# One lo part in eight of the similarity stage made by VectorE in place of GpSimd, out of a PSUM bank

## The chip, the cores and the metric

The kernel runs on one core of a Trainium2 chip. The metric is the device time of one execution in microseconds (us), the median of several runs. The engines are called as the profile calls them: PE is TensorE's matmul, PEld its weight load, DVE is VectorE, ACT is ScalarE, POOL is GpSimd, SP is SyncE.

## The reference

The input x has 64 batches of 128 steps by 512 nodes. A layer norm over the nodes and a relu give h; the nodes are then compared by cosine over the steps of a batch, the similarities are summed over the batches, the 153 largest of each row are kept, and the normalised graph mixes the projected h. The part that matters here is `mean_sim`.

```python
h = jnp.maximum(_layernorm(x, axis=-1), 0.0)
xn = jnp.transpose(h, (2, 0, 1))
x_norm = xn / jnp.maximum(jnp.linalg.norm(xn, axis=-1, keepdims=True), 1e-12)
mean_sim = jnp.einsum('nbl,mbl->nm', x_norm, x_norm) / B
_, idx = jax.lax.top_k(mean_sim, k + 1)
...
xw = jnp.einsum('nbl,lo->nbo', xn, weight)
out = jnp.einsum('sd,sbl->dbl', An, xw) + bias
x = x + _L0_gnn_ref(h, adj, L0_gnn_bias)
```

## The kernel before

The kernel has three stages. The first, to about 156 us, reads x once, normalises it and sums the 512x512 Gram matrix of the unit vectors of all 64 batches in PSUM (`gram` and `cross`). The second, to about 200 us, finds the largest entries and builds the graph while PE projects the batches. The third reads x again, mixes and stores.

In the first stage the 64 batches go in 32 groups of G = 2 (j = 0 and 1), one iteration i of `first_half` per group on every engine, software-pipelined: at iteration i DVE takes the statistics of group i+1 (`bn_stats`, L510) and runs a Newton step for the inverse norms (L488 to L501), ACT makes relu and squares of group i-1 (L369, L377), POOL the lo part of those squares (L317), and PE sums the squares of group i-2 (L917, L918). For group i-4, PE broadcasts the inverse norms over the partitions into PSUM, `bank[j]`, by eight matmuls (L899, four for each j); DVE multiplies h by that bank into the ring `wide` (`unit_vectors`, L526); ACT rounds `wide` to float16 (`hi_part`, L383); POOL subtracts that from `wide` and so makes the lo part (L322). `parts` holds both. One iteration later PE adds the group's products hi·hi, hi·lo and lo·hi to the Gram matrix (`gram_step`, L937 to L944).

PE's order within an iteration is: broadcast of j = 0 and of j = 1 for group i-4, then for each j the sum of squares of group i-2 and the Gram step of group i-5. A broadcast waits for `inv_ready` (DVE's Newton step of the iteration before) and for `wide_ready` (DVE has read the bank of the group before). A Gram step waits for `lo_ready` alone, which POOL raises.

DVE's order within an iteration is: the variance and the clamped sums (L532, L538), `bn_stats` of j = 0, the Newton reciprocal (L488, which waits for ACT's root, L389), `bn_stats` of j = 1, then the unit vectors of both j between the Newton steps, the shift (L568) and `bn_aggr` (L578). POOL's order is: lo of the squares j = 0, lo part j = 0, lo of the squares j = 1, lo part j = 1.

Iterations in the middle are hardware loops (`Fori`) whose body is four iterations long: PE's covers i = 5 to 8, 9 to 12 and so on, seven passes; DVE's i = 6 to 9 and so on, six passes. The other iterations are unrolled.

Of the kernel before, what the change touches and what calls it, by code (L numbers as in the profile page):

```python
# [19 lines left out]
def adaptive_gcn_block(nc: bass.Bass, x: bass.AP, adj: bass.AP, bias: bass.AP, out: bass.AP):  # L20
# [6 lines left out]
    ALU = mybir.AluOpType  # L27
# [6 lines left out]
    G = 2  # L34
# [33 lines left out]
    with ctx:  # L68
# [96 lines left out]
        bank = [pb("bank0"), pb("bank1")]  # L165
        norm_scale = cross[:, 2 * P:4 * P].rearrange("p (b c) -> p b c", c=NC)

        last_bank, halves = (own_bank, bank[0]), (slice(0, N // 2), slice(N // 2, N))

        def project_bank(b):  # L170
# [26 lines left out]
        wide_ready = sem("wide_ready")  # L197
        hi_ready = sem("hi_ready")
        lo_ready = sem("lo_ready")
        dve_step = sem("dve_step")  # L200
        norm_scaled = sem("norm_scaled")
        gram_done = sem("gram_done")
# [97 lines left out]
        def _(pool):  # L300
# [8 lines left out]
            def first_half(q, i):  # L309
                for j in range(G):  # L310
                    if 0 <= i - 1 < NG:

                        k = ((i - 1) * G + j) % 4
                        pool.wait_ge(square_ready, (q - 1) * G + j + 1)
                        if i - 1 >= 2:
                            pool.wait_ge(summed, (q - 1) * G - 3 + j)
                        nc.gpsimd.tensor_tensor(squares_lo[:, k], squares[:, k], upper_half(squares, k),  # L317
                                                ALU.subtract).then_inc(square_split[j], 1)
                    if 0 <= i - 4 < NG:
                        b, k = (q - 4) * G + j, ((i - 4) * G + j) % 4  # L320
                        pool.wait_ge(hi_ready, b + 1)
                        nc.gpsimd.tensor_tensor(parts[:, b, 1, :], wide[:, k], parts[:, b, 0, :],  # L322
                                                ALU.subtract).then_inc(lo_ready, 1)
# [32 lines left out]
        def _(act):  # L356
# [4 lines left out]
            def first_half(q, i):  # L361
# [18 lines left out]
                def hi_part(j):  # L380
                    b = (q - 4) * G + j
                    act.wait_ge(wide_ready, b + 1)
                    nc.scalar.activation(parts[:, b, 0, :], wide[:, ((i - 4) * G + j) % 4],  # L383
                                         ACT.Copy).then_inc(hi_ready, 1)

                new, old = 0 <= i - 1 < NG, 0 <= i - 4 < NG
                def take_root():
# [95 lines left out]
        def _(dve):  # L483
# [29 lines left out]

                return (q - i % NS) * (16 // NS) + (16 if i % NS else 0)

            def first_half(q, i):
                var_cols = slice(G * NC, NQ)
                newton = rsqrt_newton(power[:, q], root[:, i % 2], first_guess, inv_t, inv[:, i % NS],
                                      (newton_a, newton_b, newton_c), q + 1)

                def unit_vectors(j):
                    b, u = (q - 4) * G + j, (i - 4) % NS
                    dve.wait_ge(bcast_ready, b + 1)
                    if i - 4 >= 2:
                        dve.wait_ge(lo_ready, b - 3)
                    nc.vector.scalar_tensor_tensor(out=wide[:, (u * G + j) % 4], in0=h_ring[:, u, j], scalar=XN_SCALE,  # L526
                                                   in1=bank[j][:], op0=ALU.mult, op1=ALU.mult).then_inc(wide_ready, 1)

                live = i < NG + LEAD
                if i < NG:  # L530
# [14 lines left out]
                    unit_vectors(1)  # L545
                if not first and i + 1 < NG:
                    bn_stats(q + 1, i + 1, 0)
                if live:
                    dve.wait_ge(root_ready, q + 1)
                    newton[0]()  # L550
# [40 lines left out]
            last.then_inc(mean_ready, 1)  # L591
            for q in range(6):
                first_half(q, q)
            with dve.Fori(6, 27, 4) as q:
                for i in range(6, 10):
                    first_half(q + (i - 6), i)
            for q in range(30, NG):
                first_half(q, q)
            dve.wait_ge(s_w_in, 32)
# [282 lines left out]
        def _(pe):  # L882
# [3 lines left out]
                nc.tensor.matmul(t[:], zeros[:, 0:P], zeros[:], start=True, stop=False, skip_group_check=True)  # L886
            pe.wait_ge(s_const, 2)

            def first_half(q, i):
                def broadcast(j):  # L890

                    b, r = (q - 4) * G + j, (i - 1) % NS
                    if j == 0:
                        pe.wait_ge(inv_ready, q)
                    if i - 4 >= 1:
                        pe.wait_ge(wide_ready, b - 1)
                    for c in range(NC):
                        k = j * NC + c
                        last = nc.tensor.matmul(bank[j][:, c * P:(c + 1) * P], inv[:, r, k:k + 1].to_broadcast([P, P]),  # L899
                                                ident[:], is_transpose=True, start=True, stop=True)  # L900
                    last.then_inc(bcast_ready, 1)
# [22 lines left out]
                for j in range(G):  # L924
                    if 0 <= i - 2 < NG:
                        sum_squares(j)
                    if i < 5:
                        add_zeros(8 if i == 4 and j == 1 else 4 if i == 4 else 3)
                    if 0 <= i - 5 < NG:
                        gram_step((q - 5) * G + j, i - 5 == NG - 1 and j == G - 1)  # L930

            def gram_step(b, final):
                pe.wait_ge(lo_ready, b + 1)
                for i in range(NC):
                    own = slice(i * P, (i + 1) * P)
                    hi_i, lo_i = parts[:, b, 0, own], parts[:, b, 1, own]
# [16 lines left out]

            for q in range(2, 5):
                first_half(q, q)
            with pe.Fori(5, 30, 4) as q:
                for i in range(5, 9):
                    first_half(q + (i - 5), i)
            for q in range(33, NG + 4):
                first_half(q, q)  # L960

# [123 lines left out]
```

## Time and profile before

| what | value |
|---|---|
| median of 3 runs | 370.02 us (369.93 to 371.03) |
| the profiled execution, its own time | 371.68 us |
| its span, first to last instruction | 369.9 us |
| PE busy | 355.8 us (96%) |
| PEld busy | 235.9 us (64%) |
| DVE, ACT busy | 244.6 us (66%), 239.0 us (65%) |
| POOL busy | 214.8 us (58%) |
| lo parts of the first stage on POOL (L322) | 64 of 1168 ns mean, 74.5 us |
| chain that ended last | PE 93%, DMA 2%, ACT 2%, DVE 2%, issue 1% |

A busy share is a mean over the stages: POOL's 58% is nearly 100% in the first stage and under half in the others. The profile models the ends of matmuls, so PE's load is read from the starts of its instructions. A row of the timeline has the start, the duration, the engine, the line and what is written from what; in brackets stands the idle time before and what ended it. "issue" is idle time for which the profile shows no other engine.

### The profile page before, as it was taken

The numbers are of one execution on the slowest core, as the hardware profiler recorded it, in microseconds if no ns is written. First come the engines' busy times: TensorE is split into PE (matmuls) and PEld (weight loads), VectorE is DVE, ScalarE is ACT, GpSimd is POOL, SyncE is SP. The second block draws the span as 40 slices with busy tenths as digits, with TensorE's granted clock in tenths as the row PEclk, the third lists the DMA queues.
The fourth block names the chain that finished last, engine by engine and source line by source line (L and its number), as shares of the span: only waits on it lengthen the run. The fifth ranks groups of instructions, "written<-read, shape, count | busy, mean of one in ns | idle before, by whom it ended". The sixth has DMA issues, their size and how long they took to land.

```text
span 369.9 us, 11104 instructions
## 1 busy us (share of the span) xinstructions
PE 355.8 (96%) x3290; PEld 235.9 (64%) x3290; DVE 244.6 (66%) x699; ACT 239.0 (65%) x402; POOL 214.8 (58%) x205
## 2 busy tenths in 40 slices
PE   2899999999999999999999999999999999999997
PEld 0478788787888788899997444444444444444444
DVE  5798888887888856799947545454555545455442
ACT  4889998898989893388889544444344443444440
POOL 1689999999999998310303534444453544444330
PEclk9999999999999999999999999999999999999999
DMA  7443433334333106000000366557665676556633
GB/s 227 148 146 116 136 147 114 113 113 144 130 123 113 57 16 214 2 2 4 2 4 2 114 217 191 198 189 227 202 198 190 204 225 197 197 182 220 225 115 113
DMA packets 26594, 50.64 MB, mean 137 GB/s; under 512 B 1744, under 2 KB 2128, under 8 KB 26576
## 3 DMA queue, kind: packets, MB, share of 16 engines
q1 hardware_dynamic: 26576, 50.40, 41.8%
q8 instruction: 11, 0.18, 0.2%
q14 instruction: 7, 0.06, 0.1%
HBM read 33.62 MB, written 16.78 MB: 136 GB/s over the span
## 4 chain that ended last, share of the span: by engine, by line
PE 93%; DMA 2%; ACT 2%; DVE 2%; issue 1%; DVEq 0%
PE gram L1040 11%; PE gram L1041 11%; PE gram L1042 11%; PE gram L937 10%; PE bank L899 8%; PE gram L944 6%; PE gram L942 6%; PE cross L939 4%; PE own_bank L1041 4%; PE own_bank L1042 4%; PE own_bank L1040 4%; DMA x_ring<-in_x_dram 2%; PE bank L971 2%; PE bank L970 2%; PE bank L972 2%; PE small L918 2%
## 5 line engine op out<-in xcount | busy, mean ns | idle before, releaser
L342 POOL TENSOR_TENSOR parts<-wide,parts 128x512 f32 x64 | 74.0, 1159 | 100.7 <-ACT parts L426 100.7
L426 ACT ACTIVATE parts<-wide 128x512 f32 (+1 forms) x64 | 40.5, 633 | 84.4 <-DVE wide L843 84.4
L854 DVE SCALAR_TENSOR_TENSOR h_ring<-gram,out_scale,x_ring 128x512 f32<-128x512 f32 x48 | 36.0, 751 | 63.5 <-PE gram L1042 61.0
L322 POOL TENSOR_TENSOR parts<-wide,parts 128x512 f32 (+1 forms) x64 | 74.5, 1168 | 4.4 <-ACT parts L383 4.4
L937 PE MATMUL gram<-parts 128*128 (+4 forms) x256 | 76.1, 299 | 0.0
L317 POOL TENSOR_TENSOR squares_lo<-squares 128x512 f16<-128x512 f32 x64 | 67.0, 1047 | 10.8 <-ACT squares L377 10.8
L1040 PE MATMUL gram<-an_hi,parts 128*128 128x512 f16 x192 | 72.8, 379 | 0.5 <-ACT parts L422 0.5
L1042 PE MATMUL gram<-an_lo,parts 128*128 128x512 f16 x192 | 72.8, 379 | 0.0
L1041 PE MATMUL gram<-an_hi,parts 128*128 128x512 f16 x192 | 72.8, 379 | 0.0
L939 PE MATMUL cross<-parts 128*128 (+1 forms) x256 | 56.0, 219 | 0.0
L369 ACT ACTIVATE h_ring<-x_ring,shift,inv 128x512 f32<-128x512 f32 x64 | 51.2, 800 | 3.7 <-DVE shift L568 3.7
L944 PE MATMUL gram<-parts 128*128 (+3 forms) x192 | 52.3, 272 | 0.0
L942 PE MATMUL gram<-parts 128*128 (+3 forms) x192 | 52.2, 272 | 0.0
L383 ACT ACTIVATE parts<-wide 128x512 f32 (+1 forms) x64 | 39.8, 623 | 16.9 <-DVE wide L526 16.8
L526 DVE SCALAR_TENSOR_TENSOR wide<-h_ring,bank 128x512 f32<-128x512 f32 x64 | 43.3, 683 | 6.0 <-PE bank L899 6.0
L510 DVE BATCH_NORM_STATS2 stats<-x_ring 128x6 f32<-128x512 f32 x64 | 42.4, 664 | 2.5 <-DMA x_ring<-in_x_dram 2.5
L843 DVE TENSOR_TENSOR wide<-parts,cross 128x512 f32 (+1 forms) x64 | 43.2, 678 | 1.0 <-POOL parts L342 0.9
L377 ACT ACTIVATE squares<-h_ring 128x512 f32<-128x512 f32 x64 | 39.8, 623 | 0.4
L463 ACT ACTIVATE x_ring<-x_ring,bias_t 128x1024 f32<-128x1024 f32 x32 | 36.2, 1135 | 0.0
L899 PE MATMUL bank<-ident,inv 128*128 128x128 f32 x256 | 34.1, 277 | 1.5 <-issue 1.5
L1040 PEld LDWEIGHTS gram<-an_hi,parts 128*128 (+1 forms) x192 | 18.8, 98 | 23.2 <-issue 0.6
L1042 PEld LDWEIGHTS gram<-an_lo,parts 128*128 (+1 forms) x192 | 18.8, 98 | 22.6
(159 smaller groups left out, 697.3 us busy)
## 6 DMA issues: line engine op xcount, KB each, us to landing
x_ring<-in_x_dram SPq DMA_DIRECT2D x63, 512.0 KB, 4.0
out_dram<-h_ring SPq DMA_DIRECT2D x31, 512.0 KB, 3.0
x_ring<-in_x_dram SPq DMA_DIRECT2D x2, 256.0 KB, 2.8
out_dram<-h_ring SPq DMA_DIRECT2D x1, 256.0 KB, 2.0
out_dram<-h_ring SPq DMA_DIRECT2D x2, 128.0 KB, 1.7
w<-in_adj_dram SPq DMA_DIRECT2D x1, 64.0 KB, 5.2
bias_t<-in_L_gnn_bias_dram SPq DMA_DIRECT2D x1, 0.5 KB, 5.9
```

Source lines behind the costliest of these rows:

```text
L317: nc.gpsimd.tensor_tensor(squares_lo[:, k], squares[:, k], upper_half(squares, k), ALU.subtract).then_inc(square_split[j], 1)
L322: nc.gpsimd.tensor_tensor(parts[:, b, 1, :], wide[:, k], parts[:, b, 0, :], ALU.subtract).then_inc(lo_ready, 1)
L342: nc.gpsimd.tensor_tensor(parts[:, b, 1, :], wide[:, k], parts[:, b, 0, :], ALU.subtract).then_inc(xw_lo, 1)
L369: nc.scalar.activation(h_ring[:, u, j], x_ring[:, u, j], ACT.Relu, bias=shift[:, u, j:j + 1], scale=inv[:, u, G * NC + j:G * NC + j + 1]). ...
L899: last = nc.tensor.matmul(bank[j][:, c * P:(c + 1) * P], inv[:, r, k:k + 1].to_broadcast([P, P]), ident[:], is_transpose=True, start=True, ...
L937: nc.tensor.matmul(gram_row[i], hi_i, parts[:, b, 0, i * P:N], start=False, stop=final and i == NC - 1, skip_group_check=True)
L939: last = nc.tensor.matmul(cross[:, own], hi_i, lo_i, start=False, stop=final, skip_group_check=True)
L942: nc.tensor.matmul(gram_row[i][:, P:], hi_i, parts[:, b, 1, right], start=False, stop=False, skip_group_check=True)
L944: nc.tensor.matmul(gram_row[i][:, P:], lo_i, parts[:, b, 0, right], start=False, stop=final, skip_group_check=True)
L1040: nc.tensor.matmul(to[:, part], parts[:, b, 0, cols], an_hi[:, c, part], start=c == 0, stop=False)
L1041: nc.tensor.matmul(to[:, part], parts[:, b, 1, cols], an_hi[:, c, part], start=False, stop=False)
L1042: last = nc.tensor.matmul(to[:, part], parts[:, b, 0, cols], an_lo[:, c, part], start=False, stop=c == NC - 1)
```

## The change

For j = 1 of the groups g with g % 4 == 2 and g below 28 (2, 6, 10, 14, 18, 22 and 26: seven of 64 batches; "one in eight" is meant within the loops), DVE writes the unit vectors back into `bank[1]`, over the broadcast that it reads, instead of into `wide`. ACT reads that bank for the hi part. POOL leaves that lo part out. DVE makes it itself one iteration later (`split_unit_vectors`), between `bn_stats` of j = 0 and the Newton reciprocal, by a subtraction of hi from the bank, once ACT has raised `hi_ready`, and raises a new semaphore, `vector_lo_ready`. PE's Gram step of that batch waits for `vector_lo_ready`, and so does PE's next broadcast into `bank[1]`, that of the following group. The counts of `lo_ready` are renumbered, and DVE's and PE's loops count passes p instead of iterations q.

```diff
@@ -165,6 +165,14 @@
         bank = [pb("bank0"), pb("bank1")]
         norm_scale = cross[:, 2 * P:4 * P].rearrange("p (b c) -> p b c", c=NC)
 
+        def on_vector(g, j):
+
+            return j == 1 and g % 4 == 2 and g < NG - 4
+
+        def split_before(g, j):
+
+            return sum(not on_vector(k, m) for k in range(g + 1) for m in range(G) if (k, m) < (g, j))
+
         last_bank, halves = (own_bank, bank[0]), (slice(0, N // 2), slice(N // 2, N))
 
         def project_bank(b):
@@ -197,6 +205,7 @@
         wide_ready = sem("wide_ready")
         hi_ready = sem("hi_ready")
         lo_ready = sem("lo_ready")
+        vector_lo_ready = sem("vector_lo_ready")
         dve_step = sem("dve_step")
         norm_scaled = sem("norm_scaled")
         gram_done = sem("gram_done")
@@ -316,7 +325,7 @@
                             pool.wait_ge(summed, (q - 1) * G - 3 + j)
                         nc.gpsimd.tensor_tensor(squares_lo[:, k], squares[:, k], upper_half(squares, k),
                                                 ALU.subtract).then_inc(square_split[j], 1)
-                    if 0 <= i - 4 < NG:
+                    if 0 <= i - 4 < NG and not on_vector(i - 4, j):
                         b, k = (q - 4) * G + j, ((i - 4) * G + j) % 4
                         pool.wait_ge(hi_ready, b + 1)
                         nc.gpsimd.tensor_tensor(parts[:, b, 1, :], wide[:, k], parts[:, b, 0, :],
@@ -380,8 +389,8 @@
                 def hi_part(j):
                     b = (q - 4) * G + j
                     act.wait_ge(wide_ready, b + 1)
-                    nc.scalar.activation(parts[:, b, 0, :], wide[:, ((i - 4) * G + j) % 4],
-                                         ACT.Copy).then_inc(hi_ready, 1)
+                    of = bank[j][:] if on_vector(i - 4, j) else wide[:, ((i - 4) * G + j) % 4]
+                    nc.scalar.activation(parts[:, b, 0, :], of, ACT.Copy).then_inc(hi_ready, 1)
 
                 new, old = 0 <= i - 1 < NG, 0 <= i - 4 < NG
                 def take_root():
@@ -513,18 +522,32 @@
 
                 return (q - i % NS) * (16 // NS) + (16 if i % NS else 0)
 
-            def first_half(q, i):
+            def first_half(q, i, p=None):
                 var_cols = slice(G * NC, NQ)
+
+                def split_count(g, j):
+
+                    here = split_before(g, j)
+                    return here if p is None else p * (4 * G - 1) + here
                 newton = rsqrt_newton(power[:, q], root[:, i % 2], first_guess, inv_t, inv[:, i % NS],
                                       (newton_a, newton_b, newton_c), q + 1)
 
                 def unit_vectors(j):
                     b, u = (q - 4) * G + j, (i - 4) % NS
                     dve.wait_ge(bcast_ready, b + 1)
-                    if i - 4 >= 2:
-                        dve.wait_ge(lo_ready, b - 3)
-                    nc.vector.scalar_tensor_tensor(out=wide[:, (u * G + j) % 4], in0=h_ring[:, u, j], scalar=XN_SCALE,
+                    to = wide[:, (u * G + j) % 4]
+                    if on_vector(i - 4, j):
+                        to = bank[j][:]
+                    elif i - 4 >= 2:
+                        dve.wait_ge(lo_ready, split_count(i - 6, j) + (not on_vector(i - 6, j)))
+                    nc.vector.scalar_tensor_tensor(out=to, in0=h_ring[:, u, j], scalar=XN_SCALE,
                                                    in1=bank[j][:], op0=ALU.mult, op1=ALU.mult).then_inc(wide_ready, 1)
+
+                def split_unit_vectors():
+                    b = (q - 5) * G + 1
+                    dve.wait_ge(hi_ready, b + 1)
+                    nc.vector.tensor_tensor(parts[:, b, 1, :], bank[1][:], parts[:, b, 0, :],
+                                            ALU.subtract).then_inc(vector_lo_ready, 1)
 
                 live = i < NG + LEAD
                 if i < NG:
@@ -545,6 +568,8 @@
                     unit_vectors(1)
                 if not first and i + 1 < NG:
                     bn_stats(q + 1, i + 1, 0)
+                if i >= 5 and on_vector(i - 5, 1):
+                    split_unit_vectors()
                 if live:
                     dve.wait_ge(root_ready, q + 1)
                     newton[0]()
@@ -591,9 +616,9 @@
             last.then_inc(mean_ready, 1)
             for q in range(6):
                 first_half(q, q)
-            with dve.Fori(6, 27, 4) as q:
+            with dve.Fori(0, 6) as p:
                 for i in range(6, 10):
-                    first_half(q + (i - 6), i)
+                    first_half(p * 4 + i, i, p)
             for q in range(30, NG):
                 first_half(q, q)
             dve.wait_ge(s_w_in, 32)
@@ -886,7 +911,7 @@
                 nc.tensor.matmul(t[:], zeros[:, 0:P], zeros[:], start=True, stop=False, skip_group_check=True)
             pe.wait_ge(s_const, 2)
 
-            def first_half(q, i):
+            def first_half(q, i, p=0):
                 def broadcast(j):
 
                     b, r = (q - 4) * G + j, (i - 1) % NS
@@ -894,6 +919,8 @@
                         pe.wait_ge(inv_ready, q)
                     if i - 4 >= 1:
                         pe.wait_ge(wide_ready, b - 1)
+                        if on_vector(i - 5, j):
+                            pe.wait_ge(vector_lo_ready, p + (i - 5) // 4 + 1)
                     for c in range(NC):
                         k = j * NC + c
                         last = nc.tensor.matmul(bank[j][:, c * P:(c + 1) * P], inv[:, r, k:k + 1].to_broadcast([P, P]),
@@ -927,10 +954,13 @@
                     if i < 5:
                         add_zeros(8 if i == 4 and j == 1 else 4 if i == 4 else 3)
                     if 0 <= i - 5 < NG:
-                        gram_step((q - 5) * G + j, i - 5 == NG - 1 and j == G - 1)
-
-            def gram_step(b, final):
-                pe.wait_ge(lo_ready, b + 1)
+                        gram_step((q - 5) * G + j, i - 5, j, p, i - 5 == NG - 1 and j == G - 1)
+
+            def gram_step(b, g, j, p, final):
+                if on_vector(g, j):
+                    pe.wait_ge(vector_lo_ready, p + g // 4 + 1)
+                else:
+                    pe.wait_ge(lo_ready, p * (4 * G - 1) + split_before(g, j) + 1)
                 for i in range(NC):
                     own = slice(i * P, (i + 1) * P)
                     hi_i, lo_i = parts[:, b, 0, own], parts[:, b, 1, own]
@@ -953,9 +983,9 @@
 
             for q in range(2, 5):
                 first_half(q, q)
-            with pe.Fori(5, 30, 4) as q:
+            with pe.Fori(0, 7) as p:
                 for i in range(5, 9):
-                    first_half(q + (i - 5), i)
+                    first_half(p * 4 + i, i, p)
             for q in range(33, NG + 4):
                 first_half(q, q)
 
```

On PE the piece is the start of the iteration that follows such a group, the third copy in PE's loop body (i = 7), before:

```order
L939 MATMUL cross<-parts 128x128
L896 ISA [waits inv_ready]
L899 MATMUL bank0<-ident,inv 128x128 [waits wide_ready]
L899 MATMUL bank0<-ident,inv 128x128 x3
L899 MATMUL bank1<-ident,inv 128x128 [waits wide_ready]
L899 MATMUL bank1<-ident,inv 128x128 x3
```

and in the changed kernel (L926 is the broadcast, L899 before):

```order
L969 MATMUL cross<-parts 128x128
L921 ISA [waits inv_ready]
L926 MATMUL bank0<-ident,inv 128x128 [waits wide_ready]
L926 MATMUL bank0<-ident,inv 128x128 x3
L923 REGISTER_ALU [waits wide_ready]
L926 MATMUL bank1<-ident,inv 128x128 [waits vector_lo_ready]
L926 MATMUL bank1<-ident,inv 128x128 x3
```

The second broadcast's first matmul now waits for `vector_lo_ready`, with `wide_ready` taken by a register instruction ahead of it.

On DVE the piece is the same iteration, from the clamp of the sums to the second `bn_stats`, before:

```order
L535 ISA
L538 ISA [waits summed]
L538 TENSOR_SCALAR power<-small 128x8
L509 REGISTER_ALU
L510 BN_STATS stats<-x_ring 128x6 [waits x_loaded0]
L488 RECIPROCAL own_bank<-root 128x10 [waits root_ready]
L510 BN_STATS stats<-x_ring 128x6
```

and in the changed kernel (L497 is the reciprocal, L519 `bn_stats`):

```order
L558 ISA
L561 ISA [waits summed]
L561 TENSOR_SCALAR power<-small 128x8
L518 REGISTER_ALU
L519 BN_STATS stats<-x_ring 128x6 [waits x_loaded0]
L549 ISA [waits hi_ready]
L549 TENSOR_TENSOR parts<-bank1,parts 128x512
L497 RECIPROCAL own_bank<-root 128x10 [waits root_ready]
L519 BN_STATS stats<-x_ring 128x6
```

A wait for `hi_ready` and a TENSOR_TENSOR of 128x512 stand between the first `bn_stats` and the reciprocal.

## Rows read from the trace of the kernel before

**Rows 1.** Busy time by stretch (us, instructions, then clock, DMA share, GB/s).
```profile
core 0: us, PE busy (x) PEld busy (x) DVE busy (x) ACT busy (x) POOL busy (x), PEclk, DMA share, GB/s
...
80.00:100.00 20.00, 19.76 (x246) 16.35 (x244) 16.83 (x60) 18.02 (x34) 20.00 (x19) 1.00 0.35 124
```

**Rows 2.** Timeline of POOL (start us, duration us, what), 78 to 97 us.
```profile
78.89 1.05 POOL L317 TENSOR_TENSOR squares_lo<-squares 128x512 f16<-128x512 f32 x1
...
95.80 1.05 POOL L317 TENSOR_TENSOR squares_lo<-squares 128x512 f16<-128x512 f32 x1
```

**Rows 3.** Timeline of PE, 93.6 to 98.7 us: one group of the steady stage.
```profile
93.63 1.04 PE L899 MATMUL bank<-ident,inv 128*128 128x128 f32 x8
94.50 0.17 PE L917 MATMUL small<-ones_hi,squares 128*128 128x1 bf16 x1
...
94.71 0.38 PE L937 MATMUL gram<-parts 128*128 x1
...
96.33 0.38 PE L937 MATMUL gram<-parts 128*128 x1
...
97.75 1.04 PE L899 MATMUL bank<-ident,inv 128*128 128x128 f32 x8
```

**Rows 4.** Waits of PE from 20 to 156 us: total us, times, longest.
```profile
PE bank L899 <- issue: 1.5, 6, 0.3
```

**Rows 5.** Chain that ended last, 80 to 108 us: start, us, what.
```profile
89.23 0.24 issue
89.47 1.08 PE bank L899 x8
...
106.37 1.08 PE bank L899 x8
```

**Rows 6.** Timeline of DVE, 93.6 to 99 us.
```profile
96.73 0.69 DVE L510 BATCH_NORM_STATS2 stats<-x_ring 128x6 f32<-128x512 f32 x1
97.68 0.22 DVE L488 RECIPROCAL own_bank<-root 128x10 f32<-128x10 f32 x1 [0.25 <-ACT root L389]
...
98.48 0.69 DVE L526 SCALAR_TENSOR_TENSOR wide<-h_ring,bank 128x512 f32<-128x512 f32 x1
```

**Rows 7.** Timeline of ACT, 93.6 to 99 us.
```profile
96.22 0.61 ACT L383 ACTIVATE parts<-wide 128x512 f32 x1
```

**Rows 8.** Groups by line and shape, DVE and ACT (count, busy us, mean ns).
```profile
L854 DVE SCALAR_TENSOR_TENSOR h_ring<-gram,out_scale,x_ring 128x512 f32<-128x512 f32 x48 | 36.0, 751 | 63.5 <-PE gram L1042 61.0 <-ACT x_ring L463 2.4
...
L828 DVE TENSOR_TENSOR an_lo<-sim,an_hi 128x512 f16<-128x512 f32 x4 | 2.8, 688 | 1.5 <-ACT an_hi L454 1.4
...
L383 ACT ACTIVATE parts<-wide 128x512 f32 x56 | 34.8, 622 | 10.2 <-DVE wide L526 10.2
L422 ACT ACTIVATE parts<-bank 128x512 f32<-128x512 f32 x34 | 20.1, 601 | 3.3 <-PE bank L972 1.7
```

**Rows 9.** Timeline of all engines, 29 to 30.8 us: group 3's broadcast.
```profile
29.15 0.61 ACT L383 ACTIVATE parts<-wide 128x512 f32 x1
...
29.67 0.69 DVE L510 BATCH_NORM_STATS2 stats<-x_ring 128x6 f32<-128x512 f32 x1
...
29.77 1.08 PE L899 MATMUL bank<-ident,inv 128*128 128x128 f32 x8
...
30.61 0.22 DVE L488 RECIPROCAL own_bank<-root 128x10 f32<-128x10 f32 x1 [0.24 <-ACT root L389]
30.69 0.17 PE L917 MATMUL small<-ones_hi,squares 128*128 128x1 bf16 x1
```

**Rows 10.** Timeline of DVE, 88.8 to 93.6 us: the first group of a loop pass.
```profile
90.24 0.69 DVE L526 SCALAR_TENSOR_TENSOR wide<-h_ring,bank 128x512 f32<-128x512 f32 x1 [0.42 <-PE bank L899]
90.84 0.16 DVE L497 TENSOR_TENSOR inv_t<-inv_t,own_bank 128x10 f32<-128x10 f32 x1
```

**Rows 11.** Timelines of DVE and PE at 14 us: a PE wait that DVE ends.
```profile
13.86 0.15 DVE L538 TENSOR_SCALAR power<-small 128x8 f32<-128x8 f32 x1
...
14.07 0.18 PE L917 MATMUL small<-ones_hi,squares 128*128 128x1 bf16 x1 [1.46 <-DVE power L538]
```

## The prediction

> **What bounds the kernel now.** I read the busy times by stretch first, because the change touches only the first stage. There POOL is busy all of the 20 us from 80 to 100, PE 19.76 of them, DVE 16.83 [rows 1]. Two engines look full, and the change unloads one of them. So the question is which one the other waits for.
>
> The timeline of POOL gives its pace: from the squares' lo part at 78.89 to the one at 95.80, 16 instructions without a gap, 16.91 us [rows 2]. That is 4.23 us a group of four instructions, so POOL never stops. The timeline of PE gives its own pace: broadcast at 93.63, first sum of squares at 94.50 (0.87 later), Gram step j = 0 at 94.71, Gram step j = 1 at 96.33 (1.62 later, sum of squares of j = 1 included), next broadcast at 97.75 (1.42 later) [rows 3]. That is 4.12 us a group, each piece starting where the one before has issued its last matmul. At the turn of the loop PE pauses: the chain has 0.24 us of "issue" ahead of the broadcast at 89.47, and from there to the same place a pass later, at 106.37, are 16.90 us [rows 5]. Three groups of 4.12 and one that holds the turn make that, about 0.4 us for the turn. So PE and POOL have the same pace, 16.9 us a pass, and the pace alone doesn't say who leads.
>
> The list of PE's waits says it: from 20 to 156 us there is one line, six times "issue" at the broadcast, 1.5 us in all, and none for POOL [rows 4]. The chain names no engine there either. I conclude that PE runs at its own pace from end to end of the stage, and that POOL, though full, delivers in time. What PE loses in this stage the end loses, since the Gram matrix ends it and PE carries 93% of the chain.
>
> **The change part by part.**
>
> *POOL loses seven instructions* (L322). Seven times a quarter of 4.23 us, 1.06 us each, are 7.4 us of POOL time. PE doesn't wait for POOL, so I cost this at nothing. The cover is PE's own stream; without it the gain would be bounded by PE's turns of the loop (first rival).
>
> *DVE gains seven subtractions.* The trace has none from PSUM to float16 beside an ACT result. The nearest is the same operation out of SBUF, L828, 688 ns; the upper bound is 751 ns, the 128x512 instruction with a PSUM operand on L854 [rows 8]. I take 0.69. Instructions overlap a little: the unit vectors at 90.24 last 0.69, to 90.93, and the next starts at 90.84, 0.09 earlier [rows 10]. In a middle iteration `bn_stats` at 96.73 ends at 97.42, so the subtraction starts at about 97.34. ACT's hi part, started at 96.22, ends at 96.83 [rows 7], so the wait for `hi_ready` costs nothing; behind it are DVE's reciprocal, the Newton steps and the next unit vectors. The subtraction ends at 98.03. The reciprocal, which starts at 97.68 after 0.25 of waiting for ACT's root [rows 6], moves to about 97.95: DVE falls back 0.27 us, and so do the unit vectors at 98.48. At the loop's turn DVE waits 0.42 us for the broadcast [rows 10], which takes that back once a pass, and there is one such group a pass. So DVE's load costs nothing by itself. Without that cover 0.27 us would add up each pass, 1.6 us over six.
>
> *Writing the bank and reading it.* The unit vectors go to PSUM in place of SBUF, and ACT reads PSUM: 601 ns from a bank on L422 against 622 from `wide` on L383 [rows 8]. I cost both at nothing; these are 0.02 us with 0.5 us of room before the subtraction.
>
> *PE gains a wait in the next broadcast of j = 1.* This is where the price lies. Behind it on PE are the two sums of squares and two Gram steps of that iteration; DVE's second unit vectors wait for it.
>
> In a middle iteration the broadcast starts at 97.75, and its eight matmuls take 0.87 us [rows 3], so the fifth starts at 98.19. The subtraction ends at 98.03. When DVE ended a PE wait, PE started 0.06 after it (13.86 + 0.15 = 14.01, then 14.07) [rows 11]. So PE could go on at 98.09, 0.10 before it wants to. That is little room, and PE may have to load weights anew after such a wait, so I put each of the five middle cases (g = 6 to 22) between 0 and 0.16 us (late by the 0.06 of the longer subtraction, plus 0.10 for the weights), and take 0.02, near the lower end where the row puts it. Five times 0.02 are 0.1 us. For g = 26 there is no `bn_stats` left in that iteration, so the subtraction comes earlier and costs nothing.
>
> The first case is g = 2, while the pipeline still fills and DVE is late against PE. The broadcast of group 3 starts at 29.77, the sum of squares behind it at 30.69, so the fifth matmul starts at about 30.23. But `bn_stats` of that iteration starts only at 29.67 and ends at 30.36; ACT's hi part has ended at 29.76 [rows 9]. The subtraction runs from 30.28 to 30.97, and PE goes on at 31.03, 0.80 us late. Nothing takes that back: PE has no wait behind it that could shrink. The bounds are 0.7 (a subtraction as short as 0.6) and 0.86 (0.751).
>
> *The loops' form.* PE's and DVE's register instructions stay the same in number to within one a pass, beside matmuls that are queued already: nothing.
>
> **The sum** is 0.80 + 0.1 = 0.9 us longer, with 0.7 to 1.7 from the bounds. The profiled execution took 371.68 us, with a span of 369.9 us; it would take 372.6. It lies 1.66 above the median of the runs shown, 370.02, so I predict the median: 370.02 + 0.9 = **370.9 us**, 0.24% more. A measurement of this kernel can't tell less than 0.3% (1.1 us) from no change.
>
> **Rivals.**
>
> *POOL leads and the turn of the loop is a wait for it.* Equal paces, 16.91 and 16.90 us a pass [rows 2, 5], would follow if each pause of PE at the turn were a hidden wait. Then POOL, relieved of 1.06 us a pass, would let PE go at 4.12 us a group: seven turns of 0.4 us less, 2.8 us, against the 0.9 of waits, so 368.1 us. For it speaks POOL's full row [rows 1]; against it that the pause stands at the turn alone, and that no wait for POOL is listed [rows 4]. I give it 0.07. The Trainium skill, "Perfetto Trace Analysis", section "Identifying the Most-Contended Engine", says to optimise the engine with the highest occupancy first, and to judge PE by its weight loads and not by its matmuls. By that rule POOL (20.00 of 20) and not PE (weight loads 16.35 of 20) [rows 1] is the one to relieve, and the result would be this rival's; the starts of PE's matmuls, which follow each other without room, disagree.
>
> *The subtraction is late every time.* DVE's 0.10 us of room in the middle iterations goes if DVE comes to such a group late by more than that, for instance because the 0.27 us of the last one isn't taken back at the turn. Then PE stops at `bank[1]` at all six loop groups: 0.80 + 5 x 0.3 = 2.3 us, 372.3 us. It decides from a subtraction that ends over 0.10 later against the broadcast than worked out. For it speaks how little 0.10 is; against it the 0.42 us in which DVE waits at each turn. I give it 0.20.
>
> *The stop at group 3 isn't there or is made up*, because DVE catches up earlier in the changed kernel; then the time is 370.0 us. The rows give no way for it: 0.07.
>
> **How the numbers follow.** The forecast gets 0.66, the late subtraction 0.20, POOL's lead 0.07, no effect 0.07. Within the forecast, 0.07 lie above 1.1 us. So slower has 0.20 + 0.07 = 0.27, the same 0.59 + 0.07 = 0.66, faster 0.07. The range leaves out POOL's lead below and the worst of the late case above: from 369.8, no effect with the scatter of a median, to 372.2.
>
> **What would show it.** After: PE has one long stop at the broadcast of group 3, about 0.8 us, ended by DVE's subtraction, and almost none at the later ones; POOL shows gaps in the first stage, waiting for ACT; the pass of PE's loop stays at 16.9 us; everything from 40 us on comes about 0.8 us later. Wrong would be a pass shorter than 16.8 us (POOL led) or one of 17.2 (late every time).

## Result and profile after

The changed kernel takes 368.81 us (median of 6 runs, 367.52 to 369.15) against 371.10 us of the kernel before on the same chip (6 runs, 369.93 to 371.51). The ratio is 0.9934, with a 95% interval of 0.9911 to 0.9957: 2.3 us faster, and well clear of 0.3%. The forecast of 370.9 us had the sign wrong; the time lies below its range.

The page of the kernel after begins like this; the second line gives the busy time of each engine, the last one the chain's shares. The profiled execution took 368.9 us.
```profile
span 367.1 us, 11089 instructions
...
PE 354.5 (97%) x3290; PEld 235.0 (64%) x3290; DVE 246.7 (67%) x706; ACT 238.8 (65%) x402; POOL 207.5 (57%) x198
...
PE 90%; DVE 5%; ACT 3%; issue 1%; DMA 1%; DVEq 0%; ACTq 0%
```
POOL has lost seven instructions (205 to 198) and DVE has gained seven (699 to 706), as the diff says. Busy times from 80 to 100 us after the change, in the columns of [rows 1]:
```profile
80.00:100.00 20.00, 20.00 (x256) 16.46 (x255) 17.51 (x65) 18.24 (x34) 18.79 (x19) 1.00 0.39 127
```
PE went from 19.76 of 20 us to 20.00, and POOL from 20.00 to 18.79. PE's list of waits from 20 to 156 us, which had six times "issue" before [rows 4], now has one line (total us, times, longest):
```profile
PE bank L926 <- DVE parts L549: 0.6, 1, 0.6
```
The chain, between 54 and 90 us (start, us, what), has no "issue" left:
```profile
55.01 0.88 PE bank L926 x8
...
59.12 0.88 PE bank L926 x8
...
63.24 0.88 PE bank L926 x8
...
67.36 0.88 PE bank L926 x8
...
71.48 0.88 PE bank L926 x8
```
From 55.01 to 71.48 are 16.47 us a pass, four groups of 4.12, where [rows 5] had 16.90. The turn of the loop costs nothing any more.

Where the time went is seen from the starts of the broadcasts. From group 1's to group 31's, PE took 126.55 us before (21.40 to 147.95) and 124.17 after (21.02 to 145.19): 2.38 us less, about the difference of the medians. The pauses at the seven turns (0.58 us at the first, about 0.4 at the next five, 0.16 at the last), with the 0.04 us beside each and what POOL's lo parts held up otherwise, came to 3.2 us more than what is left of them; one stop of 0.8 us is new. That stop is at group 3. The timeline of all engines there (start, duration, what, idle time before and what ended it):
```profile
29.27 0.64 PE L926 MATMUL bank<-ident,inv 128*128 128x128 f32 x4
...
29.78 0.67 DVE L549 TENSOR_TENSOR parts<-bank,parts 128x512 f32 x1
...
30.51 0.65 PE L926 MATMUL bank<-ident,inv 128*128 128x128 f32 x4 [0.60 <-DVE parts L549]
```
The fifth matmul starts 1.24 us after the first, elsewhere 0.44: 0.80 late. (The 0.60 counts from the modelled end of the fourth.) It starts 0.06 after the subtraction's end at 30.45.

### The profile page after: what moved, and what is told of

It is laid out like the page before. It is cut to its first block, busy times and chain, and to the rows that moved or that the text cites. A ratio compares the mean times of both kernels' runs of the same rounds, so it can differ in the third digit from the quotient of the medians.

```text
span 367.1 us, 11089 instructions
## 1 busy us (share of the span) xinstructions
PE 354.5 (97%) x3290; PEld 235.0 (64%) x3290; DVE 246.7 (67%) x706; ACT 238.8 (65%) x402; POOL 207.5 (57%) x198
## 4 chain that ended last, share of the span: by engine, by line
PE 90%; DVE 5%; ACT 3%; issue 1%; DMA 1%; DVEq 0%; ACTq 0%
PE gram L1070 11%; PE gram L1072 11%; PE gram L1071 11%; PE gram L967 9%; PE bank L926 7%; PE gram L972 5%; PE gram L974 5%; PE own_bank L1072 4%; PE own_bank L1070 4%; PE own_bank L1071 4%; PE cross L969 4%; PE bank L1002 2%; PE bank L1001 2%; PE bank L1000 2%; PE small L945 2%; PE gram L1000 1%
## 5 line engine op out<-in xcount | busy, mean ns | idle before, releaser
L435 ACT ACTIVATE parts<-wide 128x512 f32 (+1 forms) x64 | 40.5, 633 | 84.4 <-DVE wide L868 84.4
L331 POOL TENSOR_TENSOR parts<-wide,parts 128x512 f32 (+1 forms) x57 | 66.2, 1163 | 9.4 <-ACT parts L393 9.4
L393 ACT ACTIVATE parts<-wide 128x512 f32 (+1 forms) x57 | 35.5, 624 | 15.0 <-DVE wide L543 14.8
L519 DVE BATCH_NORM_STATS2 stats<-x_ring 128x6 f32<-128x512 f32 x64 | 42.3, 664 | 2.1 <-DMA x_ring<-in_x_dram 2.1
L543 DVE SCALAR_TENSOR_TENSOR wide<-h_ring,bank 128x512 f32<-128x512 f32 x57 | 38.5, 681 | 3.8 <-PE bank L926 3.8
L926 PE MATMUL bank<-ident,inv 128*128 128x128 f32 x256 | 34.1, 277 | 0.6 <-DVE parts L549 0.6
```

## The experiments

The question was why the turn lost its 0.4 us, and why no wait at the later groups took its place. The expectations below speak of these theories. **S**: PE's sequencer itself waits for POOL's lo part at each Gram step, unseen in the list of waits, and the turn costs something only where the sequencer gets on too late; so POOL sets the pace, and its relief is the gain. Its rival is that the loops' new form (`Fori(0, 7)` with counts worked out from `p`) or the place of the turn is what matters. **A**: DVE's ring has no room beyond what the change uses. Its rival is that DVE has room to spare, so that only the sum of its work matters little.

**The loop's form alone.** Against the changed kernel:
```diff
-            return j == 1 and g % 4 == 2 and g < NG - 4
+            return False
...
-                    return here if p is None else p * (4 * G - 1) + here
+                    return here if p is None else p * (4 * G) + here
```
with the same `4 * G` in PE's Gram step. 

> The changed kernel with no batch given to DVE: only the loops' form (passes p counted, wait values worked out from p) is left of the change. Theory S (POOL leads: PE's instruction stream waits for POOL's lo parts, so it reaches the turn of the loop without a lead, and the turn shows as a pause): nothing gained, the broadcasts of a pass 16.9 us apart with 0.4 us of pause at the turn, within 0.3% of the kernel before. Rival L (the new form makes the turn of the loop cheap): the pause is gone, 16.5 us a pass, 2.8 us or 0.8% faster than before.

Measured: 371.05 us against 371.06, ratio 1.001 (0.9992 to 1.0027), and PE's waits are those of [rows 4] again:
```profile
PE bank L926 <- issue: 1.5, 6, 0.4
```
The rewritten loops are worth nothing; the pause stands or falls with where the lo part is made.

**POOL loaded again.** As the changed kernel, but POOL makes a subtraction that nobody reads, in each iteration in which DVE took one off it:
```diff
+                        if 0 <= i - 4 < NG and on_vector(i - 4, j):
+                            nc.gpsimd.tensor_tensor(an_lo[:, 0], squares[:, k], upper_half(squares, k),
+                                                    ALU.subtract)
                         nc.gpsimd.tensor_tensor(squares_lo[:, k], squares[:, k], upper_half(squares, k),
```


> The changed kernel with one more POOL instruction in each pass, a second subtraction of the squares (about 1.05 us) into a tile that nobody reads then, in the iteration that lost its lo part. Theory S: POOL is full again, the pause at the turn is back (pass 16.9 us), and with the stop at group 3 the time is 2.5 to 3.2 us above the changed kernel, that is 0 to 0.3% above the kernel before. Rival L, or any gain that comes from DVE or PE alone: POOL's load doesn't matter, pass 16.5 us, the time of the changed kernel.

Measured: 370.44 us against 371.06, ratio 0.9979 (0.9963 to 0.9995): most of the gain is gone, though less than expected (0.2% below the kernel before, not 0 to 0.3% above). POOL's timeline from one of the added instructions to the next:
```profile
63.49 1.06 POOL L327 TENSOR_TENSOR an_lo<-squares 128x512 f16<-128x512 f32 x1
...
68.61 1.18 POOL L334 TENSOR_TENSOR parts<-wide,parts 128x512 f32 x1
...
80.31 1.07 POOL L327 TENSOR_TENSOR an_lo<-squares 128x512 f16<-128x512 f32 x1
```
and its chain:
```profile
71.89 1.08 PE bank L929 x8
...
88.57 0.13 issue
88.70 1.08 PE bank L929 x8
```
POOL's pass is 80.31 - 63.49 = 16.82 us, and PE's is 88.70 - 71.89 = 16.81. PE has no more work than in the changed kernel, yet it takes POOL's pace, pause at the turn included. That is S, and no property of DVE's part, which is still there. What is left of the gain has two sources in the trace: the added subtraction takes 1.06 us where the lo part took 1.17, so the pass is 16.81 us and not 16.90; and of the turns behind the stop at group 3 the first has no pause and the second 0.13 us.

**PE's loop written out.** In the kernel before:
```diff
-            with pe.Fori(5, 30, 4) as q:
-                for i in range(5, 9):
-                    first_half(q + (i - 5), i)
-            for q in range(33, NG + 4):
+            for q in range(5, NG + 4):
                 first_half(q, q)
```


> The kernel before with PE's first-stage loop written out, so that PE has no turn at all. Theory S: POOL still needs 4.23 us a group, so PE can't go faster: four groups in 16.9 us, no pause at a turn, but small ones at the Gram steps, waits for POOL; the time within 0.3% of the kernel before. Rival T (the turn is PE's own cost of 0.4 us and POOL only happens to have the same pace): four groups in 16.5 us, 2.8 us or 0.8% faster.

Measured: 370.83 us against 371.06, ratio 0.9986 (0.9973 to 1.0). There is no turn now, and nearly nothing is gained. The broadcasts come every 4.12 us up to about 46 us, and then every 4.23 us to the end of the stage, which is a quarter of POOL's 16.91 [rows 2]. From group 1 to group 31 PE takes 125.76 us, 0.8 less than before, all of it ahead of 46 us. PE's timeline of one group:
```profile
92.69 1.04 PE L899 MATMUL bank<-ident,inv 128*128 128x128 f32 x8
...
95.19 0.17 PE L917 MATMUL small<-ones_hi,squares 128*128 128x1 bf16 x1
...
95.49 0.39 PE L937 MATMUL gram<-parts 128*128 128x512 f16 x1
...
96.92 1.04 PE L899 MATMUL bank<-ident,inv 128*128 128x128 f32 x8
```
From sum of squares to Gram step are 0.30 us here, where [rows 3] had 0.21 (94.50 to 94.71). POOL's lo part for that step:
```profile
94.27 1.17 POOL L322 TENSOR_TENSOR parts<-wide,parts 128x512 f32 x1
```
It ends at 95.44, and the Gram step starts 0.05 later. So PE waits for POOL in every group, by 0.1 us. Yet the busy times say
```profile
80.00:100.00 20.00, 20.00 (x252) 16.48 (x249) 16.84 (x64) 17.91 (x33) 20.00 (x20) 1.00 0.37 112
```
and its list of PE's waits from 40 to 140 us is empty: a matmul's modelled end covers a gap of 0.1 us. The written-out loop only moved POOL's hold from the turn to the Gram steps.

**How the turn hides the wait.** With these two in hand the traces of before and after can be read again, at one turn each. Before: POOL's lo part of the last batch ahead of the turn, PE's register step of that Gram step (of the line's records: operation, count, duration in ns, start), and PE's matmuls:
```profile
69.30 1.17 POOL L322 TENSOR_TENSOR parts<-wide,parts 128x512 f32 x1
```
```profile
L937 PEldq FUSED_REGOPS  x1: 60/60/60, 70.5 to 70.5; - x1
```
```profile
70.72 0.38 PE L937 MATMUL gram<-parts 128*128 x1
...
72.54 0.65 PE L899 MATMUL bank<-ident,inv 128*128 128x128 f32 x4 [0.23 <-issue]
```
The lo part ends at 70.47, the sequencer's step follows at 70.5, the Gram matmul at 70.72: the sequencer is 0.2 us ahead of its engine. That is no single case: in the kernel before, this step starts 0.04 us after the end of a lo part at seven of the eight Gram steps of a pass (all but the first behind the turn, 0.29), and in the changed kernel at three of the seven that POOL feeds. The branch at the loop's end takes it another 0.21 us, at 72.0:
```profile
L956 PEldq COMPARE_BRANCH  x1: 208/208/208, 72.0 to 72.0; - x1
```
and PE, which has nothing queued by then, starts the broadcast at 72.54, 2.07 us after the lo part. The same three views after the change:
```profile
67.80 1.16 POOL L331 TENSOR_TENSOR parts<-wide,parts 128x512 f32 x1
```
```profile
69.90 0.38 PE L967 MATMUL gram<-parts 128*128 x1
...
71.32 0.93 PE L926 MATMUL bank<-ident,inv 128*128 128x128 f32 x7
```
```profile
L986 PEldq COMPARE_BRANCH  x1: 213/213/213, 70.5 to 70.5; - x1
```
The lo part ends at 68.96, 0.94 ahead of its Gram step; the branch, just as long, runs 0.8 us before the broadcast at 71.32, while matmuls are still queued. The broadcast comes 2.36 us after the lo part, without a pause. Over all the turns from 70 to 125 us the distance from lo part to broadcast is 2.07 in the kernel before and 2.10 with the loop's form alone and with POOL loaded again, each with a pause; it is 2.36 to 2.40 in the changed kernel, without one. So the turn needs 2.1 us from POOL's lo part, and PE's own stream covers them only where the lo part is early. Between two turns the kernel before runs at PE's 4.12 us a group while POOL needs 4.23: the broadcast comes 2.07, 2.00, 1.89 and 1.78 us after the lo part, and the next turn makes up for what was lost. That is why the paces were equal.

**POOL's relief alone.** Neither POOL nor DVE makes the seven lo parts; PE takes the hi part in their place (so the similarity lacks these lo terms), and the unit vectors stay in SBUF. The core of the edit, against the changed kernel:
```diff
-                    pe.wait_ge(vector_lo_ready, p + g // 4 + 1)
+                    pe.wait_ge(hi_ready, b + 1)
...
-                    hi_i, lo_i = parts[:, b, 0, own], parts[:, b, 1, own]
+                    hi_i, lo_i = parts[:, b, 0, own], parts[:, b, low, own]
...
-                if i >= 5 and on_vector(i - 5, 1):
-                    split_unit_vectors()
```


> The seven lo parts are made by no engine; PE uses the hi part in their place, so its instructions stay the same in number and size, and the lo terms of these batches are left out of the result. DVE writes wide as before and has no subtraction, and no broadcast waits for one. Theory S: passes of 16.5 us without a pause and no stop at group 3, so 0.8 us less than the changed kernel: about 3.1 us (0.85%) faster than before. Rival L: the same, since the form is the same; it is told apart by the run with the form alone. Rival D (DVE's subtraction and the bank's wait cost more than the one stop): over 1.2 us less than the changed kernel.

Measured: 507.3 us. This time compares with nothing: the other similarities send the second stage through its long search on DVE, in which line 703 runs 132 times. The first stage can be read, by its busy times and PE's one wait from 20 to 156 us:
```profile
80.00:100.00 20.00, 20.00 (x258) 16.62 (x256) 16.99 (x65) 18.48 (x35) 19.11 (x19) 1.00 0.39 131
```
```profile
PE bank L920 <- issue: 0.2, 1, 0.2
```
It goes from group 1's broadcast to group 31's in 123.97 us. There is no stop at group 3. The groups ahead of the first turn take 4.24, 4.23 and 4.16 us, the one at the turn 4.47 and the next 4.16; from there on every group takes 4.12, 16.48 a pass, but for the last two of the stage. So POOL's relief gives the whole of the shorter pass without any work on DVE. What DVE's work costs on top is the stop; in the changed kernel the first turn behind it has no pause. The changed kernel takes 124.17 us, 0.2 more, which is hardly above what two profiles of one kernel differ by (0.16, see the next run).

**The changed kernel once more**, unedited, beside the three edits that follow. 

> The changed kernel once more, beside the next three on the same chip, for the size of the difference between them: 2.2 to 2.5 us faster than the kernel before, passes of 16.5 us, one stop of 0.8 us at the broadcast of group 3.

Measured: 368.62 us against 371.27, ratio 0.9923 (0.9903 to 0.9942). That is 2.65 us faster, a little more than expected. A pass is 16.48 us again, the stop at group 3 is 0.75 us, and group 1 to group 31 takes 124.33 us, 0.16 more than in the other profile of this kernel.

**The subtraction first.** DVE makes the lo part ahead of `bn_stats`, to shorten the stop at group 3:
```diff
-                if not first and i + 1 < NG:
-                    bn_stats(q + 1, i + 1, 0)
                 if i >= 5 and on_vector(i - 5, 1):
                     split_unit_vectors()
+                if not first and i + 1 < NG:
+                    bn_stats(q + 1, i + 1, 0)
```


> The changed kernel with DVE's subtraction ahead of the first bn_stats of its iteration instead of behind it. The stop at group 3 shrinks from 0.8 to 0.3 us, as the subtraction then waits only for ACT's hi part. Theory A (DVE and ACT have almost no room left in a pass: DVE's lag behind the broadcast falls by only 0.06 us a group): the wait for hi of 0.1 to 0.2 us in each pass isn't made up, passes of 16.6 us, and the time is within 0.5 us of the changed kernel. Rival B (DVE has the 0.4 us a pass that the forecast counted on): passes stay at 16.5 us, 0.45 us less than the changed kernel.

Measured: 370.27 us, ratio 0.9971 (0.9957 to 0.9985), 1.65 us slower than the changed kernel. The stop at group 3 went from 0.80 to 0.48 us, as meant, but DVE's list of waits now has
```profile
DVE parts L549 <- ACT parts L393: 1.4, 6, 0.2
```
about 0.2 us for ACT's hi part at each such group. DVE is late by that much, and so are its unit vectors, ACT's hi parts and POOL's lo parts: the turns have their 2.10 us from lo part to broadcast again, and a pass takes about 16.75 us. 0.2 us of DVE's time a pass undo more than half of the gain. So A's direction is borne out and B's isn't, but A too fell short: it had passes of 16.6 us and a time within 0.5 us of the changed kernel.

**DVE loaded more.** One more instruction of the same length beside each subtraction:
```diff
+        spare = sb("spare", [P, 6])
...
                     split_unit_vectors()
+                    if i + 1 < NG:
+                        nc.vector.bn_stats(spare[:], x_ring[:, (i + 1) % NS, 0])
```


> The changed kernel with one more bn_stats of 128x512 (0.66 us) on DVE in each pass, behind the subtraction, into a tile that nobody reads. Theory A (no room on DVE): the pass grows by 0.5 to 0.6 us to about 17.0, the gain is gone, 3 to 3.6 us above the changed kernel. Rival B (0.4 us of room a pass): the pass grows by at most 0.2 us, at most 1.3 us above the changed kernel.

Measured: 372.19 us, ratio 1.0022 (1.0005 to 1.0038), 3.57 us slower than the changed kernel. Its chain:
```profile
72.82 1.08 PE bank L929 x8
...
89.68 0.20 issue
89.88 1.08 PE bank L929 x8
```
A pass takes 17.06 us, more than before the change, though POOL is busy only 18.79 of 20 us in this stretch. Six groups at 0.60 us, the distance at which such DVE instructions follow each other (95.03 to 95.64 below), are 3.6 us, and a pass is 0.58 us longer than in the changed kernel: nearly nothing of it is hidden. The pause is again 2.10 us behind POOL's lo part, but POOL doesn't set the pace here: from 20 to 140 us it waits 8.5 us in all for ACT's hi parts, which come late because DVE is late (its first unit vectors behind a second instruction start 1.74 us after the broadcast, 0.95 in the changed kernel). DVE had room for the one instruction that it was given, and for no second one. That is A.

**No subtraction while the pipeline fills.** Six batches (g = 6 to 26), with the loops of all engines begun four iterations later:
```diff
-            return j == 1 and g % 4 == 2 and g < NG - 4
+            return j == 1 and g % 4 == 2 and 4 < g < NG - 4
```


> The changed kernel with the first such batch in group 6 instead of group 2 (six in place of seven), and on every engine four more iterations written out ahead of the loop, so that the loop's first pass has that group in it. Theory S: no stop at group 3 (0.8 us), PE has no turn before group 9, and POOL, not yet relieved, is behind by too little to matter by then; passes of 16.5 us afterwards: 0.6 to 0.9 us less than the changed kernel. Rival: POOL's missing relief in the first groups or the written-out code (instruction loading) costs as much as the stop: no difference.

Measured: 368.27 us against 371.27, ratio 0.9929 (0.9909 to 0.9949). There is no stop at group 3; in its place one group ahead of the first relief takes 4.39 us in place of 4.12, its Gram step held by POOL's lo part (ends at 40.06, Gram matmul at 40.24), and the next two 0.05 more each. So POOL was behind by enough to matter, against what was expected. The first stage takes 123.68 us from group 1 to group 31, 0.5 and 0.65 less than the two profiles of the changed kernel. The total can't be told from the changed kernel's.

**The same with PE's loop written out**, so that relief is seen without any turn (its only further edit is `range` in place of PE's loop). 

> The kernel that starts with group 6, with PE's first-stage loop written out as a whole, so that neither the stop at group 3 nor any turn of the loop is left on PE. Theory S: 4.12 us for every group, from the broadcast of group 1 to that of group 31 about 123.3 us (the changed kernel 124.2, the kernel before 126.5), and the time 0.3 us below the kernel that starts with group 6, which the time alone can't show. Rival: the longer program costs its loading, and the time is the same or above.

Measured: 368.43 us against 371.20, ratio 0.993 (0.9905 to 0.9955). With POOL relieved, written out or not makes no difference: 4.12 us a group in both, but for one stop of 0.19 us at the first subtraction here (123.53 us from group 1 to group 31). The four cases together, us a pass in the middle of the stage:

| | PE's loop | written out |
|---|---|---|
| POOL makes all lo parts | 16.91 | 16.92 (4 x 4.23) |
| POOL relieved of one in eight | 16.48 | 16.48 (4 x 4.12) |

The row decides and the column doesn't: the turn was never the cost.

**One lo part in sixteen.** Half the relief, all first-stage loops written out:
```diff
-            return j == 1 and g % 4 == 2 and g < NG - 4
+            return j == 1 and g in (6, 14, 22)
```


> The same with three batches given to DVE, of groups 6, 14 and 22, and the loops of all engines written out. Theory S in numbers: POOL needs 4.23 us a group; a batch less in eight groups makes it (8 x 4.23 - 1.06) / 8 = 4.10, just under PE's 4.12, so half the relief is enough: groups of 4.12 us, at most 0.5 us in all lost just ahead of a relieved group, and the time within 0.5 us of the run with one batch in four groups. Rival (the gain goes with the work moved): half of the gain is gone, groups of 4.17 us on the mean and 1.3 us more.

Measured: 368.20 us against 371.20, ratio 0.9924 (0.9899 to 0.9949). The broadcasts come every 4.23 us from group 2 to group 7, then every 4.12. Busy times:
```profile
80.00:100.00 20.00, 20.00 (x257) 16.55 (x256) 17.13 (x64) 18.24 (x35) 20.00 (x20) 1.00 0.39 133
```
POOL shows 20.00 of 20 us, as before the change [rows 1], and PE is at its own pace. By the steps of 1.057 us (16.91 / 16), 31 instructions in eight groups make 4.10 us a group, just under PE's 4.12. Three lo parts on DVE get what seven get, as S said; the rival had half of the gain gone. No version is clearly faster than the changed kernel; several are as fast.

## Why the prediction was wrong

**The step that failed** is "PE doesn't wait for POOL, so I cost this at nothing", with its grounds: "The list of PE's waits says it" [rows 4] and "POOL, though full, delivers in time". PE did wait for POOL, in its sequencer, and the 7.4 us taken off POOL were worth 3.2 us of PE's time in place of 0. The queue of matmuls hid the wait from the list, and the turn showed it under another name, "issue". With this one term at -3.2 the sum is 370.02 - 3.2 + 0.8 = 367.6 us on the median that the prediction used, or 371.10 - 2.4 = 368.7 on that of the comparison, which measured 368.81.

**The equal paces** were noticed (16.91 and 16.90 us) and then set aside for the list of waits. That two engines with different work kept the same pace to 0.1% was the sign that one waits for the other, and the stronger evidence of the two. PE's own pace was in [rows 3] as well: 4 x 4.12 = 16.48 us, which the pass after has.

**The rival that was right** is "POOL leads and the turn of the loop is a wait for it", with 368.1 us and a chance of 0.07. Its mechanism held, and its 2.8 us for the seven turns were only 0.4 short of the 3.2. What spoke against it, "that the pause stands at the turn alone", is what a sequencer with too little lead looks like. The Trainium skill, "Perfetto Trace Analysis", section "Identifying the Most-Contended Engine", says to optimise the engine with the highest occupancy first; for this change it came out right. The run with one lo part in sixteen shows where such a reading ends: POOL is as full there as before, and PE is at its own pace. The Trainium skill, "Perfetto Trace Analysis", section "Sequencer-only Instruction (DRAIN, etc)", says that a sequencer instruction's wait for a semaphore lies outside the window that the profiler reports. The trace agrees: the register step at 70.5 is shown with 60 ns, and the wait ahead of it not at all.

**The stop at group 3** was right in mechanism and size: 0.80 us. That it fits to the digit is luck, since the second profile of the changed kernel has 0.75. The 0.10 us allowed for new weights behind such a wait didn't show there: PE went on 0.06 us after the subtraction. "Nothing takes that back" was wrong, though: the first turn behind the stop had a pause of 0.58 us before and has none in the changed kernel, nor with POOL loaded again, while with POOL's relief alone and no stop 0.35 us of it were left.

**The five middle groups** were right within the bounds: 0 measured, 0.02 each taken. DVE's timeline at such a group:
```profile
95.03 0.69 DVE L519 BATCH_NORM_STATS2 stats<-x_ring 128x6 f32<-128x512 f32 x1
95.64 0.67 DVE L549 TENSOR_TENSOR parts<-bank,parts 128x512 f32 x1
96.23 0.21 DVE L497 RECIPROCAL own_bank<-root 128x10 f32<-128x10 f32 x1
```
and PE's broadcast:
```profile
96.04 1.04 PE L926 MATMUL bank<-ident,inv 128*128 128x128 f32 x8
```
The subtraction ends at 96.31, and the fifth matmul starts at 96.04 + 0.44 = 96.48: 0.17 of room, where 0.16 had been worked out (0.10 with the 0.06 that PE takes to go on). The wait for root at the reciprocal, 0.25 in [rows 6], is gone, as said.

**DVE's cover was named wrongly.** "At the loop's turn DVE waits 0.42 us for the broadcast, which takes that back once a pass": that wait [rows 10] was PE's pause seen from DVE, and it went with it. Nor was the delay 0.27 us. The start of the first unit vectors behind their broadcast grows by 0.16 us (0.79 to 0.95, at the broadcast at 63.08) at a group with a subtraction and falls by 0.06 in each of the other three, in which DVE takes that much less than PE's 4.12. So 0.18 us are taken back against 0.16 lost: that is all the room there was. The late-subtraction rival (0.20) didn't come, but the two runs with DVE delayed by 0.2 and loaded by 0.6 us show how near it was.

**Prices.** The groups of the three changed instructions (partitions x elements, count, busy us, mean ns, idle before):
```profile
L543 DVE SCALAR_TENSOR_TENSOR bank<-h_ring,bank 128x512 f32<-128x512 f32 x7 | 4.8, 687 | 0.0
...
L549 DVE TENSOR_TENSOR parts<-bank,parts 128x512 f32 x6 | 4.0, 673 | 0.0
L393 ACT ACTIVATE parts<-bank 128x512 f32 x7 | 4.0, 576 | 0.0
```
The subtraction took 673 ns where 688 were taken from [rows 8], and ACT's hi part out of PSUM 576 where 601 to 622 were the bounds. None of them moved the sum.

**What would show it** listed a pass shorter than 16.8 us as the sign that POOL led. The pass is 16.47 us. POOL's gaps came as listed, but they follow from either reading.

## What to carry to other kernels

Where two engines keep the same pace, compare each with the time that its own instructions would take back to back; the one that is slower than its own work waits for the other, whatever the list of waits says. A pause named "issue" at a loop's turn is to be followed back to the last thing that the sequencer had to wait for: if every pause ends the same time after another engine's instruction, that instruction releases it. That engine is the bound only if it has no gaps of its own: with DVE loaded more, the pause stood behind POOL's lo part as before, while POOL itself was waiting. And before work is moved to an engine with 15% of idle time, its room in the ring is to be measured, not its share: here it was one instruction in four groups, and a second one was paid for nearly in full.

## What the runs showed of the hardware

- A turn of PE's loop was free or cost up to 0.4 us, by how far the sequencer was ahead. At the turns from 50 to 125 us the broadcast came 2.07 to 2.11 us after the lo part in the five kernels with a pause there (before, the loop's form alone, POOL loaded again, the subtraction first, DVE loaded more), and 2.34 to 2.40 us after it in the changed kernel, without a pause.
- With its loop written out, PE shows 20.00 of 20 us busy and an empty list of waits while it waits for POOL by 0.1 us in every group (4.23 us a group in place of 4.12).
- POOL shows 20.00 of 20 us busy where it bounds (4.23 us a group) and where it doesn't (4.10 us of work a group).
- ACT's copy of 128x512 took 576 ns out of PSUM and 623 out of SBUF, the same line in the same run, 7 and 49 times.
